# The first attention's projections read stacked fp16 high and low halves instead of fp32 operands

## The chip, the cores and the metric

The kernel runs on one core of one Trainium2 chip. Its engines work side by side, each through its own instruction stream, and meet at semaphores: TensorE (PE, matrix products, with its weight loads shown as PEld), VectorE (DVE), ScalarE (ACT), GpSimd (POOL), and SyncE (SP), which here only issues DMAs. The metric is the time of one execution of the whole program on the device, in microseconds (us); the less the better. Each kernel is judged by the median of several executions.

## The reference, cut to what matters

A small language-model tower works on 16 batches of 1024 tokens with 64 channels each: a convolution over gathered embeddings, a gated softmax attention, a mixture of experts, a second attention, a second mixture. Only the first attention is touched by the change. Its input is normalized twice, once outside and once inside:

```python
h = h + _L0_attn_ref(_layernorm(h, axis=-1), ...)

def _L0_attn_ref(node_features, ln_gamma, ln_beta, W_qkv, W_gate, b_gate, W_final, b_final):
    H, D = (8, 32)
    x = node_features
    normed = (x - mu) / jnp.sqrt(var + EPS) * ln_gamma + ln_beta
    q, k, v = jnp.split(normed @ W_qkv.T, 3, axis=-1)       # 8 heads of 32 each
    gate = jax.nn.sigmoid(to_heads(x @ W_gate.T + b_gate))
    scores = jnp.einsum('bhid,bhjd->bhij', q, k) * D ** (-0.5)
    attn = jax.nn.softmax(scores, axis=-1)
    out = jnp.einsum('bhij,bhid->bhjd', attn, v) * gate
    return x + out.transpose(0, 2, 1, 3).reshape(B, N, H * D) @ W_final.T + b_final
```

## The kernel before, in words

**Stages.** The program runs five stages one after the other; `emit_attention0` is the second. It treats one batch after the other, and a batch is 64 units (`UNITS`): 2 groups of 4 heads, 8 tiles of 128 queries, 4 heads. A unit u is

- "score" on PE (L653): two fp16 products of 512 columns into one slot of a ring of three PSUM tiles. Queries and keys are stacked, 96 rows deep, from fp16 high and low halves (`q_st`, `k_st`), so that one product has nearly the precision of fp32.
- the row maximum on DVE (L716, tile `nmax`), then the exponential on ACT (L766, tile `exps`), which frees the slot.

**Lagging work.** Eight units behind (`LAG`), PE multiplies the exponentials with the scaled values `vz` (the event "av", L667, tile `outT`), a quarter of a query tile after each score. `vz` is made by POOL (L797) from `v` and a reciprocal of DVE (L723) in the event "values", which comes at every unit with u % 4 == 2; the product of a query tile is asked for by PE two units later. At units 8 and 40 a group is finished ("out"): DVE multiplies `outT` with the gate (L728, `gated`), and PE must wait for that before it starts the next group's av.

**The preparation of the next items** is strewn between the units by three tables. Each key is the unit after which the event is put into every engine's stream: `OWN` (group 1 of this batch), `PREV` (the output projection "proj" of the batch before), `NEXT` (group 0 of the next batch). The events are

- "stage" (POOL, three operations L813 and L815 into `split_in0`, seen as `yn`) and "base" (POOL, two operations, L819 and L821): the normalizations of the next batch;
- "xT": PE transposes `yn` (L675), DVE applies gamma and beta while it copies (L734). Rows 64 to 127 of `xT` are the normed input, rows 0 to 63 the plain one;
- "q", "k", "gate": two fp32 products of 512 columns over 64 rows (L681) into a ring slot, read by ACT (L775, L779); "v": eight fp32 products of 128 columns (L687), read by DVE (L737). The profile shows every fp32 product as two instructions;
- "high_q", "low_q", "high_k", "low_k": POOL makes the fp16 high part (L803) and the rest (L808), and SP issues twelve DMAs per tensor (L621) into the stacks.

Each such product takes a ring slot like a score. What stands in one stream at unit u is done in that order: a POOL instruction that is put ahead of `vz` delays it by its whole length.

**Start.** Before the first batch `prep_events` does all NEXT events once with nothing to hide them; ahead of them DVE scales two small weights (L709, L710).

Of the kernel before, what the change touches and what calls it, by code (L numbers as in the profile page):

```python
# [29 lines left out]
P = 128  # L30
# [65 lines left out]
def attention0_weights(ctx, nc, wqkv, wgate, bgate, wfin, bfin, gamma, beta):  # L96
    w = Weights(ctx, nc, "a0")
    w.w_n = w.tensor("w_qkv", [P, 3 * HEADS * DH], (lambda t: t[LOWER, :], wqkv))
    w.w_y = w.tensor("w_gate", [P, HEADS * DH], (lambda t: t[UPPER, :], wgate))
# [57 lines left out]
def emit_identity(nc, ctx, ident):  # L157
    with nc.semaphore("ident_zero") as zeroed, nc.Block() as block:
        @block.gpsimd
        def _(pool):  # L160
            pool.memset(ident[:, :], 0.0).then_inc(zeroed, 1)
            pool.wait_ge(zeroed, 1)
            pool.affine_select(out=ident[:, :], in_=ident[:, :], compare_op=ALU.not_equal, fill=1.0,
                               base=0, pattern=[[-1, P]], channel_multiplier=1)
# [308 lines left out]
LAG = 8  # L473

# [9 lines left out]
NEXT = {22: ("stage", 0), 25: ("base", 0), 32: ("xT", 0), 40: ("q", 0), 43: ("high_q", 0), 44: ("low_q", 0),  # L484
# [14 lines left out]
def prep_events():  # L499
    return [Event("stage"), Event("base"), Event("xT"), Event("q"), Event("high_q"), Event("low_q"),  # L500
# [52 lines left out]
def emit_attention0(nc, h_sb, stats, ident, w):  # L553
    mean, r1, r2 = stats[:, 0, :], stats[:, 2, :], stats[:, 3, :]
    schedule = attention_schedule()
    with ExitStack() as ctx:
        sb = lambda name, shape, dt=F32: ctx.enter_context(nc.sbuf_tensor(name, shape, dt))
        w_n, w_y, w_f, b_g, b_f, aff = w.w_n, w.w_y, w.w_f, w.b_g, w.b_f, w.aff
        xT = sb("xT", [P, T])
        split_in = [sb(f"split_in{i}", [P, T]) for i in range(2)]  # L560
# [32 lines left out]
        staged = s("staged")  # L593
        copied = s("copied")
# [15 lines left out]
        def _(sp):  # L610
            def body(b, b_next, events):
                for e in events:
                    if e.kind not in ("low_q", "low_k"):
# [9 lines left out]
                split_done.settle(sp)  # L623
# [3 lines left out]
        def _(pe):  # L627
# [3 lines left out]
            pe.wait_ge(w_scaled.sem, w_scaled.take())  # L631

            def body(b, b_next, events):
                unread = 0
                for e in events:
                    if e.kind in READER:
# [40 lines left out]
                    elif e.kind in ("q", "k", "gate"):  # L677
                        col = e.n * P + (HEADS * DH if e.kind == "k" else 0)
                        weight, rows = (w_y, UPPER) if e.kind == "gate" else (w_n, LOWER)
# [1254 lines left out]
```

## Time and profile before

| What | us |
|---|---|
| median of 3 runs | 3123.66 (3121.32 to 3124.05) |
| the profiled execution, its own time | 3122.59 |
| its span, first to last instruction | 3120.7 |
| PE busy over the span | 2822.1 (90%) |
| DVE busy | 2142.4 (69%) |
| ACT busy | 2010.7 (64%) |
| POOL busy | 1099.3 (35%) |
| mean granted TensorE clock | 0.955 of full speed |

The span is what the profiler recorded of one execution, and the execution's own time is 1.9 us more. The busy shares are means over five unlike stages, so they don't tell what a change in one of them is worth. The first attention runs from about 246 us to 1758 us, and in it one batch follows the other with a period of 91.9 us. The rows below are taken from the batch whose first row maximum starts at 744.4 us, unless their heading says otherwise.

### The profile page before, as it was taken

Reading aid. Unit: us, or ns where it says so; the run is one execution under the profiler, and the core shown is the slowest. Engines: PE = TensorE matmul, PEld = TensorE weight load, DVE = VectorE, ACT = ScalarE, POOL = GpSimd, SP = SyncE. Lnnn points to the kernel's source line nnn. Section 1 sums busy time; section 2 is a strip of 40 time slices with the busy share of each in tenths; the row PEclk is TensorE's granted clock in tenths of the full one; section 3 lists DMA queues with packets and bytes.
Section 4 is the critical chain, followed back from the end, with each engine's and each line's share of the span. In section 5 each row is a group of like instructions: output and inputs, shape, how many; then the busy total and the mean of one; then the engine's idle time right before and its main releaser. Section 6 shows DMA issues by size and latency. Waiting matters only on the chain. (4 is left out here: it accounts for less than half of the span.)

```text
span 3120.7 us, 51201 instructions
## 1 busy us (share of the span) xinstructions
PE 2822.1 (90%) x19862; PEld 1147.9 (37%) x19862; DVE 2142.4 (69%) x3042; ACT 2010.7 (64%) x2973; POOL 1099.3 (35%) x1030
## 2 busy tenths in 40 slices
PE   6885999999999999999999589999997999999375
PEld 3442233333333333333333234444443454554221
DVE  3443988888898888898888854454443555555576
ACT  2233888888888888888888656666663433433153
POOL 5542233233233223223322234444443222222276
PEclk9996999999999999999999789999997999999687
DMA  7650111111111111111111000000000000000011
GB/s 190 177 148 21 42 42 30 30 40 33 28 40 40 26 35 40 25 35 40 32 29 41 1 1 1 0 0 0 0 0 1 1 0 0 0 0 0 7 52 49
DMA packets 59961, 99.70 MB, mean 32 GB/s; under 512 B 22849, under 2 KB 24002, under 8 KB 59906
## 3 DMA queue, kind: packets, MB, share of 16 engines
q1 hardware_dynamic: 48130, 56.99, 7.2%
q0 software_dynamic: 11776, 41.97, 4.6%
q8 instruction: 35, 0.57, 0.1%
q14 instruction: 20, 0.16, 0.0%
HBM read 44.37 MB, written 4.19 MB: 16 GB/s over the span
## 5 line engine op out<-in xcount | busy, mean ns | idle before, releaser
L716 DVE TENSOR_REDUCE nmax<-ring 128x1 f32<-128x1024 f32 x1024 | 1190.0, 1213 | 121.9 <-PE ring L653 120.8
L766 ACT ACTIVATE exps<-ring,nmax 128x1024 f32<-128x1024 f32 x1024 | 1140.3, 1114 | 201.2 <-DVE nmax L716 199.8
L667 PE MATMUL outT<-exps,vz 128*32 128x256 f32 x8192 | 640.6, 391 | 1.6 <-POOL vz L797 1.1
L653 PE MATMUL ring<-k_stack,q_stack 96*128 96x512 f16 x2048 | 619.1, 387 | 20.6 <-DMA k_stack<-split_lo 13.1
L797 POOL TENSOR_TENSOR vz<-v,rz 128x128 f32<-128x128 f32 x257 | 102.6, 399 | 1038.0 <-DVE rz L723 953.0
L1037 ACT ACTIVATE hid<-hps,b 128x1024 f32<-128x1024 f32 x256 | 283.3, 1113 | 178.6 <-PE hps L964 178.5
L667 PEld LDWEIGHTS outT<-exps,vz 128*32 128x32 f32 x8192 | 169.1, 108 | 419.0 <-issue 337.4
L1430 DVE TENSOR_SCALAR a<-sps 128x1024 f32<-128x1024 f32 x128 | 156.2, 1220 | 211.9 <-PE sps L1331 210.4
L1464 ACT ACTIVATE a<-a 128x1024 f32<-128x1024 f32 x128 | 135.3, 1057 | 253.6 <-DVE a L1430 253.6
L653 PEld LDWEIGHTS ring<-k_stack,q_stack 96*128 96x128 f16 x2048 | 120.7, 98 | 457.1 <-ACT exps L766 314.4
L985 PE MATMUL yps<-hid,w 128*64 128x512 f32 x1024 | 267.1, 600 | 5.9 <-ACT hid L1037 4.2
L1342 PE MATMUL ops<-a,v 128*128 128x512 f32 x512 | 243.5, 598 | 10.1 <-ACT a L1464 9.4
L1091 POOL TENSOR_TENSOR acc<-acc,term 128x512 f32<-128x512 f32 x112 | 142.5, 1272 | 270.4 <-DVE term L1218 270.4
L964 PE MATMUL hps<-xs,w1h 128*64 128x512 f16 x1024 | 198.9, 382 | 5.2 <-issue 5.2
L964 PE MATMUL hps<-xs,w1l 128*64 128x512 f16 x1024 | 198.7, 381 | 0.0
L766 ACT ACTIVATION_READ_ACCUMULATOR exps<-ring,nmax 128x1 f32 x1024 | 197.4, 193 | 0.0
L1218 DVE SCALAR_TENSOR_TENSOR term<-yps,b,wb 128x512 f32<-128x512 f32 x112 | 84.0, 750 | 117.4 <-PE yps L985 116.4
L244 POOL DMA_INDIRECT win<-in_table,idx x128 | 121.6, 950 | 88.5 <-PE psT L262 64.5
L681 PE MATMUL ring<-xT,w_qkv 64*128 64x512 f32 x256 | 131.8, 637 | 16.3 <-ACT exps L766 14.8
L262 PE MATMUL psT<-ident,win 128*128 128x128 f32 x640 | 93.5, 288 | 54.2 <-DVE winT L365 26.8
L1307 POOL TENSOR_TENSOR a_ql<-a_q,a_qh 128x1024 f16<-128x1024 f32 x16 | 42.0, 2627 | 282.1 <-DVE a_qh L1439 282.1
L365 DVE COPY winT<-psT 128x640 f32<-128x640 f32 x64 | 52.7, 823 | 126.6 <-PE psT L262 126.6
(238 smaller groups left out, 3728.0 us busy)
## 6 DMA issues: line engine op xcount, KB each, us to landing
q_stack<-split_hi SPq DMA_DIRECT2D x256, 64.0 KB, 2.0
k_stack<-split_hi SPq DMA_DIRECT2D x256, 64.0 KB, 2.0
q_stack<-split_lo SPq DMA_DIRECT2D x128, 64.0 KB, 2.0
k_stack<-split_lo SPq DMA_DIRECT2D x128, 64.0 KB, 2.0
out_h<-h SPq DMA_DIRECT2D x16, 256.0 KB
win<-in_table,idx POOLq DMA_INDIRECT x128, 3.9
w1f<-in_m_w SPq DMA_DIRECT2D x2, 512.0 KB
w<-in_m_w SPq DMA_DIRECT2D x1, 512.0 KB
```

The costliest lines, as they stand in the source:

```text
L653: last = nc.tensor.matmul(tile[:, j * HALF:(j + 1) * HALF], q_st[e.group][:, e.head, e.tile * P:(e.tile + 1) * P], k_st[e.group][:, e.head ...
L667: last = nc.tensor.matmul(outT[h * DH:(h + 1) * DH, quarter], vz[:, e.n % EG, h * DH:(h + 1) * DH], e_sb[:, e.n % EG, h, quarter], start=f ...
L681: last = nc.tensor.matmul(tile[:, j * HALF:(j + 1) * HALF], weight[rows, col:col + P], xT[rows, j * HALF:(j + 1) * HALF], start=True, stop ...
L716: nc.vector.tensor_reduce(nmax[:, e.head:e.head + 1], ring[e.slot][:, :], axis=AX.X, op=ALU.max, negate=True).then_inc(max_done.sem, 1)
L766: nc.scalar.activation(e_sb[:, k, e.head, :], tile[:, :], ACT.Exp, bias=nmax[:, e.head:e.head + 1], scale=1.0, accum_out=zsum[:, k, e.head ...
L964: last = nc.tensor.matmul(hps[ht % 2][half, cols], w1[:, ht, half], xs[par][:, cols], start=(n == 0), stop=(n == 1), skip_group_check=True)
L985: last = nc.tensor.matmul(yps[expert % 2][half * D:(half + 1) * D, :], w2_sb[:, ht, :], hid[ht % 2][:, half * HALF:(half + 1) * HALF], sta ...
L1037: nc.scalar.activation(hid[ht % 2][:, :], hps[ht % 2][:, :], ACT.Gelu, bias=b1_sb[:, ht:ht + 1], scale=1.0 / WS).then_inc(gelu_done.sem, 1)
L1091: step(nc.gpsimd.tensor_tensor(acc[:, :], acc[:, :], term[e % 2][:, :], ALU.add))
L1342: last = nc.tensor.matmul(ops_[:, cols], v_sb[par][:, m * P:(m + 1) * P], a_sb[m % 2][:, cols], start=(m == 0), stop=(m == TILES - 1), ski ...
L1430: nc.vector.tensor_scalar(a_sb[m % 2][:, :], sps[m % 2][:, :], 0.0, S1 ** -0.5, ALU.max, ALU.mult).then_inc(relu_done.sem, 1)
L1464: nc.scalar.activation(a_sb[m % 2][:, :], a_sb[m % 2][:, :], ACT.Square).then_inc(a_ready.sem, 1)
```

## The change

Six things change, all of them in the first attention.

- The weights `w_qkv` and `w_gate` are loaded into both halves of the partitions, scaled by 64 (`WSA`), and split by DVE into fp16 high and low parts (`wn_hl`, `wy_hl`), once, at the start. The factor 64 is taken out again in the scales of ACT's reads and in `w_fin`.
- Two new events, "high_x" and "low_x": POOL splits `xT` into an fp16 high and low part, in `split_hi0` and `split_lo0`, after DVE has made `xT` and drained.
- SP then issues four DMAs that stack these parts into `n_stack` and `y_stack`: 128 rows of high and low part.
- "q", "k" and "gate" become, for each 512 columns, two fp16 products over 128 rows (weights high, weights low) that accumulate in PSUM, so four instructions of fp16 in the place of four of fp32. "v" becomes sixteen fp16 instructions of 128 columns.
- PE waits for the four DMAs ahead of the next batch's first "q" in the place of the wait for DVE's read of `xT`.
- The table `NEXT` is rewritten: stage 22 to 21, base 25 to 23, xT 32 to 33, high_x 35 and low_x 36 new, q 40 to 43, high_q 43 to 45, low_q 44 to 46. The others stay where they were.

```diff
-NEXT = {22: ("stage", 0), 25: ("base", 0), 32: ("xT", 0), 40: ("q", 0), 43: ("high_q", 0), 44: ("low_q", 0),
+NEXT = {21: ("stage", 0), 23: ("base", 0), 33: ("xT", 0), 35: ("high_x", 0), 36: ("low_x", 0), 43: ("q", 0),
+        45: ("high_q", 0), 46: ("low_q", 0),
...
+                    if e.kind == "low_x":
+                        sp.wait_ge(split_done.sem, split_done.take())
+                        for dst, part, rows in ((n_st[LOWER, :], hi[0], LOWER), (n_st[UPPER, :], lo[0], LOWER),
+                                                (y_st[UPPER, :], hi[0], UPPER), (y_st[LOWER, :], lo[0], UPPER)):
+                            sp.dma_start(dst, part[rows, :]).then_inc(x_stacked.sem, 16)
...
+                        if e.kind == "q" and e.n == 0:
+                            pe.wait_ge(x_stacked.sem, x_stacked.take(4 * 16))
...
                         for j in range(2):
-                            last = nc.tensor.matmul(tile[:, j * HALF:(j + 1) * HALF], weight[rows, col:col + P],
-                                                    xT[rows, j * HALF:(j + 1) * HALF], start=True, stop=True)
+                            cols = slice(j * HALF, (j + 1) * HALF)
+                            for n in range(2):
+                                last = nc.tensor.matmul(tile[:, cols], weight[n][:, col:col + P], stack[:, cols],
+                                                        start=(n == 0), stop=(n == 1))
...
                         for t in range(TILES):
-                            last = nc.tensor.matmul(tile[:, t * P:(t + 1) * P], xT[D:P, t * P:(t + 1) * P],
-                                                    w_n[D:P, col:col + P], start=True, stop=True)
+                            for n in range(2):
+                                last = nc.tensor.matmul(tile[:, t * P:(t + 1) * P], n_st[:, t * P:(t + 1) * P],
+                                                        wn_hl[n][:, col:col + P], start=(n == 0), stop=(n == 1))
...
+            for full in (w_n, w_y):
+                nc.vector.tensor_scalar(full[:, :], full[:, :], WSA, None, ALU.mult).then_inc(w_chain.sem, 1)
+            dve.wait_ge(w_chain.sem, w_chain.take(3))
+            for full, (high, low) in ((w_n, wn_hl), (w_y, wy_hl)):
+                nc.vector.tensor_copy(high[:, :], full[:, :]).then_inc(w_chain.sem, 1)
+                dve.wait_ge(w_chain.sem, w_chain.take())
+                nc.vector.tensor_tensor(low[:, :], full[:, :], high[:, :], ALU.subtract).then_inc(w_scaled.sem, 1)
...
                             nc.vector.tensor_scalar(xT[:, :], tile[:, :], aff[:, 0:1], aff[:, 1:2], ALU.mult,
                                                     ALU.add).then_inc(free.sem, 1)
+                            dve.drain().then_inc(xT_ready.sem, 1)
...
+                    elif e.kind == "high_x":
+                        pool.wait_ge(xT_ready.sem, xT_ready.take())
+                        nc.gpsimd.tensor_tensor(hi[0][:, :], xT[:, :], one[:, :].to_broadcast([P, T]),
+                                                ALU.mult).then_inc(pool_done.sem, 1)
+                        pool.wait_ge(pool_done.sem, pool_done.take())
+                    elif e.kind == "low_x":
+                        nc.gpsimd.tensor_tensor(lo[0][:, :], xT[:, :], hi[0][:, :],
+                                                ALU.subtract).then_inc(split_done.sem, 1)
```

The first place is POOL in the loop over the batches, from the split of the keys of group 1 at units 18 and 20 to the "base" operations. Before, the rows are these (`vz` is the scaled value product of unit 22):

```order
L803 TENSOR_TENSOR split_hi<-split_in,one 128x1024
L808 TENSOR_TENSOR split_lo<-split_in,split_hi 128x1024
L797 TENSOR_TENSOR vz<-v,rz 128x128
L813 ISA
L813 REGISTER_ALU
L813 TENSOR_TENSOR split_in<-h,stats 128x8x64
L813 ISA
L813 TENSOR_TENSOR split_in<-split_in,stats 128x8x64
L815 ISA
L815 TENSOR_TENSOR split_in<-split_in,stats 128x8x64
L819 TENSOR_TENSOR h<-h,b_fin 128x512
L821 TENSOR_TENSOR h<-h,split_in 128x512
```

In the changed kernel the same place of POOL's stream, from the same split to "base", reads (L824 is the line of `vz`, L848 and L850 those of "stage"):

```order
L830 TENSOR_TENSOR split_hi<-split_in,one 128x1024
L835 TENSOR_TENSOR split_lo<-split_in,split_hi 128x1024
L848 ISA
L848 REGISTER_ALU
L848 TENSOR_TENSOR split_in<-h,stats 128x8x64
L848 ISA
L848 TENSOR_TENSOR split_in<-split_in,stats 128x8x64
L850 ISA
L850 TENSOR_TENSOR split_in<-split_in,stats 128x8x64
L824 TENSOR_TENSOR vz<-v,rz 128x128
L854 TENSOR_TENSOR h<-h,b_fin 128x512
L856 TENSOR_TENSOR h<-h,split_in 128x512
```

The three operations of "stage" have moved from behind the `vz` of unit 22 to ahead of it.

The second place is PE in the same loop at units 39 to 43, where the first group ends and the next batch's "q" is projected. Before (L681 is the projection, two fp32 products):

```order
L653 MATMUL ring<-k_stack,q_stack 128x512 x2
L681 MATMUL ring<-xT,w_qkv 128x512 x2
L653 MATMUL ring<-k_stack,q_stack 128x512 x4
L667 MATMUL outT<-exps,vz 32x256 x8
L653 MATMUL ring<-k_stack,q_stack 128x512 x2
L667 MATMUL outT<-exps,vz 32x256 x8
```

And in the changed kernel at the same place (L668 is the score, L682 the av, L698 the projection):

```order
L668 MATMUL ring<-k_stack,q_stack 128x512 x6
L682 MATMUL outT<-exps,vz 32x256 x8
L668 MATMUL ring<-k_stack,q_stack 128x512 x2
L682 MATMUL outT<-exps,vz 32x256 x8
L698 MATMUL ring<-n_stack,wn_hi 128x512
L698 MATMUL ring<-n_stack,wn_lo 128x512
L698 MATMUL ring<-n_stack,wn_hi 128x512
L698 MATMUL ring<-n_stack,wn_lo 128x512
L668 MATMUL ring<-k_stack,q_stack 128x512 x2
```

The "q" of the next batch has moved from between the scores 40 and 41 to behind the two double av groups.

## Rows read from the trace of the kernel before

**Rows 1.** One batch by windows: busy us (and instructions) by engine, PEclk, DMA, GB/s
```profile
744.40:836.30 91.90, 90.63 (x740) 30.00 (x737) 81.09 (x88) 79.92 (x135) 27.86 (x29) 1.00 0.14 34
```
**Rows 2.** Instructions grouped, window 744.4 to 836.3: xcount | busy us, mean ns | idle before, releaser
```profile
L766 ACT ACTIVATE exps<-ring,nmax 128x1024 f32<-128x1024 f32 x65 | 72.4, 1114 | 12.0 <-DVE nmax L716 11.9
...
L808 POOL TENSOR_TENSOR split_lo<-split_in,split_hi 128x1024 f16<-128x1024 f32 x4 | 8.5, 2132 | 0.3
```
**Rows 3.** Timeline, ACT: start us, us, instruction, [idle before <-releaser]
```profile
785.30 1.11 ACT L766 ACTIVATE exps<-ring,nmax 128x1024 f32<-128x1024 f32 x1 [2.20 <-DVE nmax L716]
...
788.83 1.11 ACT L766 ACTIVATE exps<-ring,nmax 128x1024 f32<-128x1024 f32 x1 [0.19 <-DVE nmax L716]
...
816.69 1.11 ACT L766 ACTIVATE exps<-ring,nmax 128x1024 f32<-128x1024 f32 x1 [0.74 <-DVE nmax L716]
```
**Rows 4.** Timeline, the next batch's "q" at units 40 and 41
```profile
801.92 1.98 PE L681 MATMUL ring<-xT,w_qkv 64*128 64x512 f32 x4 [0.44 <-ACT exps L766]
802.87 1.22 DVE L728 SCALAR_TENSOR_TENSOR gated<-gate,outT 128x1024 f32<-128x1024 f32 x1
...
803.84 1.04 PE L653 MATMUL ring<-k_stack,q_stack 96*128 96x512 f16 x4
...
804.48 2.35 DVE L716 TENSOR_REDUCE nmax<-ring 128x1 f32<-128x1024 f32 x2 [0.39 <-PE ring L653]
...
805.74 1.11 ACT L766 ACTIVATE exps<-ring,nmax 128x1024 f32<-128x1024 f32 x1 [0.63 <-DVE nmax L716]
```
**Rows 5.** Timeline, "v" of group 1 at unit 27
```profile
780.82 2.05 PE L687 MATMUL ring<-w_qkv,xT 64*128 64x128 f32 x16
...
782.91 1.23 DVE L737 COPY v<-ring 128x1024 f32<-128x1024 f32 x1 [1.05 <-PE ring L687]
```
**Rows 6.** Timeline, PE, router of the later mixture: full fp16 weights, 8 columns moved
```profile
1804.45 0.17 PE L954 MATMUL side<-wrl,xs 128*128 128x8 f16 x1
1804.47 0.17 PE L953 MATMUL side<-wrh,xs 128*128 128x8 f16 x1
```
**Rows 7.** Timeline, "values" and "stage" at units 22 to 25
```profile
775.99 0.17 DVE L723 RECIPROCAL rz<-zsum 128x4 f32<-128x4 f32 x1
...
776.24 0.40 POOL L797 TENSOR_TENSOR vz<-v,rz 128x128 f32<-128x128 f32 x1
...
776.59 1.04 POOL L813 TENSOR_TENSOR split_in<-h,stats 128x512 f32 x1
776.77 0.64 PE L667 MATMUL outT<-exps,vz 128*32 128x256 f32 x8
...
779.04 1.04 POOL L815 TENSOR_TENSOR split_in<-split_in,stats 128x512 f32<-128x512 f32 x1 [0.18 <-POOL split_in L813]
...
779.57 1.11 ACT L766 ACTIVATE exps<-ring,nmax 128x1024 f32<-128x1024 f32 x1
```
**Rows 8.** Timeline of the start, ahead of the first batch
```profile
255.94 7.16 PE L681 MATMUL ring<-xT,w_qkv 64*128 64x512 f32 x8 [1.53 <-DVE xT L734]
259.81 1.02 ACT L775 ACTIVATE split_in<-ring 128x1024 f32<-128x1024 f32 x1 [15.19 <-PE ring L681]
...
267.60 2.49 SPq L621 DMA_DIRECT2D q_stack<-split_lo  x4
```
**Rows 9.** DMA issues of the page: xcount, KB each, us to landing
```profile
q_stack<-split_hi SPq DMA_DIRECT2D x256, 64.0 KB, 2.0
```
**Rows 10.** Windows in the last stage, columns as in rows 1
```profile
2990.20:3000.30 10.10, 7.11 (x35) 2.41 (x32) 7.74 (x18) 5.04 (x8) 7.35 (x7) 1.00 0.15 52
3000.60:3003.70 3.10, 0.05 (x3) 0.04 (x2) 2.94 (x8) 0.82 (x2) 2.81 (x4) 1.00 0.22 85
3003.80:3007.10 3.30, 3.30 (x10) 1.47 (x12) 1.59 (x4) 1.88 (x3) 2.97 (x3) 0.50 0.29 80
3010.60:3014.00 3.40, 1.17 (x7) 0.37 (x5) 3.23 (x9) 1.60 (x3) 2.81 (x4) 1.00 0.25 89
3014.10:3017.40 3.30, 3.30 (x12) 1.25 (x10) 1.59 (x4) 1.11 (x1) 2.26 (x2) 0.50 0.17 57
```

More of the change, by code:

```diff
@@ L97, in attention0_weights @@
     w = Weights(ctx, nc, "a0")
-    w.w_n = w.tensor("w_qkv", [P, 3 * HEADS * DH], (lambda t: t[LOWER, :], wqkv))
-    w.w_y = w.tensor("w_gate", [P, HEADS * DH], (lambda t: t[UPPER, :], wgate))
+    w.w_n = w.tensor("w_qkv", [P, 3 * HEADS * DH], (lambda t: t[UPPER, :], wqkv),
+                     (lambda t: t[LOWER, :], wqkv))
+    w.w_y = w.tensor("w_gate", [P, HEADS * DH], (lambda t: t[UPPER, :], wgate),
+                     (lambda t: t[LOWER, :], wgate))
     w.w_f = w.tensor("w_fin", [P, GROUPS, D], (whole, wfin.rearrange("(g p) o -> p g o", p=P)))
@@ L162, in _ @@
             pool.wait_ge(zeroed, 1)
+            pool.sem_inc(zeroed, -1)
             pool.affine_select(out=ident[:, :], in_=ident[:, :], compare_op=ALU.not_equal, fill=1.0,
@@ L473 @@
 LAG = 8
+WSA = 64.0
 READER = {"score": "act", "q": "act", "k": "act", "gate": "act", "xT": "dve", "v": "dve", "proj": "dve"}
@@ L499, in prep_events @@
 def prep_events():
-    return [Event("stage"), Event("base"), Event("xT"), Event("q"), Event("high_q"), Event("low_q"),
+    return [Event("stage"), Event("base"), Event("xT"), Event("high_x"), Event("low_x"), Event("q"), Event("high_q"), Event("low_q"),
             Event("k"), Event("high_k"), Event("low_k"), Event("v"), Event("gate")]
@@ L559, in emit_attention0 @@
         xT = sb("xT", [P, T])
+        wn_hl = [sb(f"wn_{n}", [P, 3 * HEADS * DH], F16) for n in ("hi", "lo")]
+        wy_hl = [sb(f"wy_{n}", [P, HEADS * DH], F16) for n in ("hi", "lo")]
+        n_st = sb("n_stack", [P, T], F16)
+        y_st = sb("y_stack", [P, T], F16)
         split_in = [sb(f"split_in{i}", [P, T]) for i in range(2)]
@@ L593, in emit_attention0 @@
         staged = s("staged")
+        xT_ready = s("xT_ready")
+        x_stacked = s("x_stacked")
+        w_chain = s("w_chain")
         copied = s("copied")
@@ L622, in body @@
                                          part[h * DH:(h + 1) * DH, :]).then_inc(stacked[e.n].sem, 16)
-                split_done.settle(sp)
+                for q in (split_done,):
+                    q.settle(sp)
             turns(sp, body)
@@ L630, in _ @@
             w.wait(pe)
-            pe.wait_ge(w_scaled.sem, w_scaled.take())
+            pe.wait_ge(w_scaled.sem, w_scaled.take(2))
             def body(b, b_next, events):
-                unread = 0
                 for e in events:
@@ L678, in body @@
                         col = e.n * P + (HEADS * DH if e.kind == "k" else 0)
-                        weight, rows = (w_y, UPPER) if e.kind == "gate" else (w_n, LOWER)
+                        weight, stack = (wy_hl, y_st) if e.kind == "gate" else (wn_hl, n_st)
                         for j in range(2):
-                            last = nc.tensor.matmul(tile[:, j * HALF:(j + 1) * HALF], weight[rows, col:col + P],
-                                                    xT[rows, j * HALF:(j + 1) * HALF], start=True, stop=True)
+                            cols = slice(j * HALF, (j + 1) * HALF)
+                            for n in range(2):
+                                last = nc.tensor.matmul(tile[:, cols], weight[n][:, col:col + P], stack[:, cols],
+                                                        start=(n == 0), stop=(n == 1))
                         last.then_inc(item_done["act"].sem, 1)
@@ L698, in body @@
                         pe.drain().then_inc(sums_ended.sem, 1)
-                for q in (w_scaled, *slot_free.values(), out_free, vz_done, staged, *stacked):
+                for q in (w_scaled, *slot_free.values(), out_free, vz_done, staged, x_stacked, *stacked):
                     q.settle(pe)
@@ L775, in body @@
                         nc.scalar.activation(split_in[i][:, :], tile[:, :], ACT.Copy,
-                                             scale=(SCALE0, 1.0)[i]).then_inc(free.sem, 1)
+                                             scale=(SCALE0 / WSA, 1.0 / WSA)[i]).then_inc(free.sem, 1)
                         act.drain().then_inc(copied.sem, 1)
@@ L821, in body @@
                         nc.gpsimd.tensor_tensor(h, h, yn[:, :, 0:D], ALU.add).then_inc(staged.sem, 1)
-                for q in (rz_done, copied, pool_done):
+                for q in (rz_done, copied, xT_ready, pool_done):
                     q.settle(pool)
```

9 lines of the change are left out of this document (3 added, 6 removed).

## The prediction

> **What bounds the kernel now.** I read the windows first. In one batch of the first attention PE is busy for 90.63 of 91.90 us, DVE for 81.09 and ACT for 79.92 [rows 1]: PE has nearly no room, the two others have 11 to 12 us. Then the groups: of ACT's 12.0 us of waiting ahead of the exponentials, 11.9 are put down to the row maxima [rows 2], which in turn wait for PE. The timeline shows where: 2.20 us behind a "v", 0.63 behind a "q", 0.74 behind the "k" of unit 48, 0.19 behind a "gate" [rows 3, 4]. Between such items the exponentials follow each other at some 1.13 us without a gap. So a batch is 64 units at the pace of ACT and DVE, plus items at which PE is late. What PE saves is worth at most these waits.
>
> How soon a late score hurts is also in the rows. A score starts at 803.84, its maximum at 804.48, its exponential at 805.74: 0.64 and 1.26 us later [rows 4]. The slot comes back to PE about 1.26 us after the exponential's start. Three slots therefore take 3.16 us a round, against 3 x 1.13 = 3.39 us that ACT needs. The ring holds 0.2 us of cover, not more: a delay of PE, or of whatever PE waits for, comes out at ACT almost whole.
>
> **TensorE's part.** A "q" holds PE from 801.92 to 803.84, 1.92 us. The two scores behind it are four fp16 instructions of the form that a projection gets now, 1.04 us with the tail of the last one, so 0.43 us for two in a row [rows 4]. Changed: 4 instructions, 0.87 us, 1.05 us less for each of 6 items in a batch. A "v" holds PE for about 1.98 us in 16 instructions of 0.11 us, and DVE starts to copy 2.09 us after its start [rows 5]. For sixteen fp16 ones with a full weight load each I have a floor: full fp16 weights with 8 columns moved come every 0.02 to 0.03 us [rows 6]. So 128 columns are bound by their streaming, a quarter of 512, 0.054 us: 0.87 us, and DVE's copy starts 1.0 us earlier. Both ends: 0.027 us (nothing but loads) gives 0.4 us, 0.11 us (as fp32) gives nothing saved.
>
> The Trainium skill speaks against the "v" in "TensorE: Matmul & The Clock Gate", section LDWEIGHTS: a load takes its columns over 1.2, which is 107 ns for 128, whatever the depth; sixteen would be an estimated 1.7 us and "v" would win 0.3 instead of 1.0 us, some 20 us over the kernel. By that rule 3158 us instead of 3138. The loads of rows 6 are of 128 columns and come four times as often, so I go by them.
>
> **What ACT gets of it**, item by item in a batch, by what waits last:
> - q(1), unit 8: 0.4 us earlier, lost again by unit 12: PE has two double av groups there and is late by itself. 0.
> - k(1), unit 12: PE no longer last; ACT's own copy is. 0.9 us with what the projection behind it starts earlier.
> - v(1) and v(0), units 27 and 56: 0.8 and 1.0 us of the 2.20. What remains is DVE's own copy, 1.23 us, and a ring slot.
> - two gates: 0.2 us each, the wait of rows 3.
> - k(0), unit 48: 0.7 us.
> - q(0): a loss. Before, ACT's copy of "q" (1.0 us) ran beside DVE's "gated" (1.22 us) [rows 4], so both cost ACT 0.63 us of waiting. Now "gated" stands at unit 40, when ACT has nothing else, and the copy at 43, when DVE has nothing. Without "q", exponentials 41, 42 and 43 come up to 0.5 us earlier; then the copy puts 1.1 us on. Net 0.5 us later.
> - xT with its drain, now beside "proj": 0.1 us later (0 to 0.3; the drain has no row, the nearest is one instruction's tail).
>
> Sum: 0.9 + 0.8 + 1.0 + 0.4 + 0.7 - 0.5 - 0.1 = 3.2 us gained per batch.
>
> **What POOL takes.** "stage" now stands ahead of the `vz` of unit 22. In the trace the low half of "k" ends at 776.12, the reciprocal of unit 22 starts at 775.99, `vz` at 776.24, and PE's av starts at 776.77, at once behind its score; "stage" runs from 776.59 to 780.08, 3.49 us for three operations of 1.04 with two waits between them [rows 7]. In the new order it starts at about 776.1, ends at 779.6, `vz` ends at 779.94, and the av can start at 780.04: 3.3 us late. On PE everything stands behind that av. Score 25 follows 0.58 us later, its exponential 1.90 us after that: 782.52, where it was 779.57 [rows 7]. That is 2.95 us of delay, and nothing behind it wins it back, since ACT and DVE run at their own pace (bounds: 2.0, if POOL gets to "stage" 1 us earlier; 3.5, all of it). Per batch 3.2 - 2.95 = 0.3 us gained: the change's win and the reordering's loss nearly cancel.
>
> The rest is covered. high_x and low_x take 2.13 us each at most [rows 2], 4.3 us, between the `vz` of units 34 and 38, which are 4.6 us apart and found POOL idle. The four DMAs take SP 2.5 us [rows 8] and land 2.0 us after issue [rows 9], 128 KB each where the row has 64; they are there some 3 us ahead of the "q" at unit 43, which has been moved for that. If that cover went, PE would wait, one for one. DVE's seven weight operations (about 4 us) run beside "stage" and "base" of the start, 6 us of POOL. The two further weight loads go beside the embedding.
>
> **Once.** At the start nothing hides the new chain: 4.0 us of POOL, 2.5 us of issues, 2.0 us of landing, 0.1 us of drain, 8.6 us; at PE's half clock a fp16 "q" is read 2.1 us after its start, where it took 259.81 - 255.94 = 3.87 us [rows 8]: 1.8 less. 6.8 us later. The first batch, whose first twenty us also run at half clock, wins about 1.5 us more than the others; the last has no NEXT, so no stall, and wins 2.0 us.
>
> Sum so far, on the profiled execution's own 3122.6 us: + 6.8 - 15 x 0.3 - 1.5 - 2.0 = 3121.4 us. This execution is 1.1 us below the median of the runs shown, so 3122.5 as a median.
>
> **TensorE's clock** decides what is left. The new stall leaves PE idle from about 776.85 to 780.04, 3.2 us, 15 times, where before the attention had no such gap and ran at 2.4 GHz. In the last stage, 3.1 us in which PE works 0.05 us are followed by 3.3 us at 1.2 GHz (0.50), and so are 3.4 us in which it works 1.17 us; but 10.1 us with 7.11 busy stay at 1.00 [rows 10]. After the stall here PE has a full load and is late, and at half clock a unit takes it 2.2 us instead of 1.1, so 3.3 to 3.4 us at half speed cost 1.7 us of ACT. [...] I take 11 of 15 stalls, at 1.5 us: 16 us. Bounds: 0, and 15 x 3.4 = 51 us with twice the cold time. The skill's same page, section on HAM oscillation, says of a kernel that waits once per iteration that it pays the cold clock in every iteration; by that, all fifteen, 15 x 1.7 = 26 us, 3148 us.
>
> Forecast: 3122.5 + 16 = 3138 us.
>
> **Rivals.**
> - A, the clock holds: the stall is there, but 3.2 us are too short among full load. For it: stretches with some idle time keep the full clock [rows 10], and the load around the gap is denser here. 3122.5 us, no change (3117 to 3130).
> - B, faster: the late `vz` does not reach ACT, because POOL has run ahead: it decides if low_k of unit 20 ends more than 3.3 us ahead of the reciprocal of unit 22. Against it, rows 7: it ended at the reciprocal's time. Then 15 x 2.95 = 44 us come back and no clock falls: 3078 us; a share of it, up to 3117.
> - C, slower: the cold time lasts twice as long, as PE's load at half clock also has waits: 11 x 3.4 = 37 us, 3160 us. The "v" that wins only 0.3 us ends there too.
> - D, the stacks land late ahead of "q" at 43: by 1 us it would cost 15 us, 3153. The 3 us of cover speak against it.
>
> **How the numbers follow.** Forecast with 6 to 15 falls, 3130 to 3155: 0.48. A 0.25. B 0.15. C 0.08. D 0.04. Within 0.2% (3117.4 to 3129.9), which is about what a measurement of this kernel can tell from no change: A, 0.25; slower 0.60; faster 0.15. The range takes in A and most of C: 3112 to 3160.
>
> **What would show it.** POOL's timeline: `vz` of unit 22 starting 3.4 us behind its reciprocal, and PE waiting 3 us for it in each batch. PEclk of the attention below 1.00, in pieces behind these waits. ACT's wait behind a "v" down from 2.20 to 1.2 us. PE's projection items at 0.87 us. A batch of 91.6 us without a fall, 93 to 94 with one. First score 7 us later. The prediction is wrong if PE's wait for `vz` is short, if PEclk stays at 1.00, or if PE waits for `n_stack`.

## The result and the profile after

The changed kernel takes 3154.05 us (median of 4 runs, 3153.50 to 3155.24), the kernel before 3122.79 us beside it (4 runs, 3121.32 to 3124.05): a ratio of 1.0101, with an interval of 1.0083 to 1.0118. The kernel became 31.3 us slower. The profiled execution took 3153.5 us, its span 3151.7, at a mean granted clock of 0.941 (before 3120.7 and 0.955).

From the page of the changed kernel, first the engines, then PE's av products (count, busy us, mean ns, idle us before them and its releaser):

```profile
PE 2743.9 (87%) x19862; PEld 1085.3 (34%) x19862; DVE 2157.5 (68%) x3048; ACT 2002.2 (64%) x2973; POOL 1164.1 (37%) x1062
...
L682 PE MATMUL outT<-exps,vz 128*32 128x256 f32 x8192 | 664.8, 404 | 56.4 <-POOL vz L824 48.3
```

PE is busy for 78 us less than before, so the change did save TensorE work, and the kernel is slower all the same. The idle time ahead of these products is put down to POOL's `vz`: PE waited 48.3 us for it. The list of waits puts a number of waits and a median length to it (sum us, count, median us):

```profile
PE outT L682 <- POOL vz L824: 48.3, 18, 3.1
```

Of this, 46.6 us are the stall of unit 24, once in each of 15 batches. The windows of one batch of the changed kernel, in the columns of [rows 1]:

```profile
757.10:850.80 93.70, 86.36 (x740) 26.30 (x744) 81.65 (x88) 79.35 (x135) 31.84 (x31) 0.96 0.16 39
```

And windows that cut an earlier stretch, two stalls long, where the granted clock changes (from the stall of the first to behind the second fall of the second):

```profile
603.00:609.70 6.70, 5.71 (x30) 1.00 (x30) 2.53 (x3) 2.25 (x5) 3.69 (x5) 0.50 0.41 103
609.80:698.40 88.60, 81.27 (x716) 25.55 (x716) 79.11 (x84) 77.61 (x132) 29.75 (x30) 1.00 0.14 35
698.60:701.90 3.30, 3.30 (x20) 0.54 (x18) 2.03 (x2) 1.20 (x2) 1.52 (x2) 0.50 0.40 99
702.00:725.80 23.80, 21.75 (x196) 8.23 (x196) 21.62 (x24) 18.36 (x31) 5.58 (x6) 1.00 0.13 30
725.90:729.20 3.30, 3.30 (x26) 0.73 (x18) 2.70 (x4) 2.74 (x5) 0.40 (x1) 0.50 0.00 0
```

Against [rows 1] PE has 4.3 us less work, DVE and ACT have the same, and the batch is 1.8 us longer. The pieces show where: the clock is 0.50 (1.2 GHz) for 6.7 us from 603.0, then for 3.3 us from 698.6, and a second time in the same batch for 3.3 us from 725.9. Before, the whole batch stood at 1.00. This pattern goes through the kernel: a batch has either one fall of 6.8 us or two of 3.4, and the periods of the batches alternate between about 93.69 and 94.07 us. In all, 15 falls stand behind the stalls, eight of them of 6.8 us, and seven more behind the second place. The falls lie behind two places. The first is the stall, unit 24 of the batch at 693 us, on all engines:

```profile
693.71 0.17 DVE L749 RECIPROCAL rz<-zsum 128x4 f32<-128x4 f32 x1
693.78 1.04 POOL L848 TENSOR_TENSOR split_in<-h,stats 128x512 f32 x1
693.95 0.61 PE L668 MATMUL ring<-k_stack,q_stack 96*128 96x512 f16 x2
...
696.23 1.04 POOL L850 TENSOR_TENSOR split_in<-split_in,stats 128x512 f32<-128x512 f32 x1 [0.18 <-POOL split_in L848]
...
697.23 0.40 POOL L824 TENSOR_TENSOR vz<-v,rz 128x128 f32<-128x128 f32 x1
697.68 0.64 PE L682 MATMUL outT<-exps,vz 128*32 128x256 f32 x8 [3.12 <-POOL vz L824]
698.25 0.82 PE L668 MATMUL ring<-k_stack,q_stack 96*128 96x512 f16 x2
...
700.37 1.11 ACT L793 ACTIVATE exps<-ring,nmax 128x1024 f32<-128x1024 f32 x1 [3.02 <-DVE nmax L742]
```

The reciprocal is ready at 693.88, "stage" keeps POOL until 697.2, `vz` starts 3.35 us behind the reciprocal's end, where [rows 7] had it at once, and PE waits 3.12 us. The score that starts at 698.25 already takes 0.82 us for what took 0.61 at 693.95. The second place is PE at units 41 to 44 of the same batch, where "q" stood before and now doesn't:

```profile
722.87 0.61 PE L668 MATMUL ring<-k_stack,q_stack 96*128 96x512 f16 x2 [0.40 <-ACT exps L793]
...
724.06 0.61 PE L668 MATMUL ring<-k_stack,q_stack 96*128 96x512 f16 x2 [0.59 <-ACT exps L793]
...
725.17 1.36 PE L682 MATMUL outT<-exps,vz 128*32 128x256 f32 x16 [0.50 <-DVE gated L754]
```

Three waits of 0.4 to 0.6 us with two scores between them, and the clock falls at 725.9, in the middle of the av products behind them.

The spacing of the starts of the exponentials, taken unit by unit and averaged over batches 2 to 13 (counted from 0), says what each place costs. In us (e1, e2 and e3 are experiments, below):

| Units | before | after | e1 | e2 | e3 |
|---|---|---|---|---|---|
| 24–26 (stall) | 3.46 | 8.26 | 3.46 | 6.33 | 3.46 |
| 27–28 ("v") | 4.54 | 3.83 | 3.65 | 3.72 | 3.66 |
| 40–43 ("gated", "q") | 6.26 | 7.50 | 7.39 | 7.79 | 6.24 |
| batch of 64 units | 91.95 | 93.87 | 88.76 | 92.18 | 87.77 |

Over the attention, from its first to its last exponential, that makes 1464.7 us before and 1487.3 after: 22.6 us of the 31. The start makes 8.3 us: from the first operation of "stage" to the first exponential it was 37.7 us and is 46.0. The embedding ahead was 1.2 us shorter in this execution, the stages behind 1.3 us longer.

### The profile page after: what moved, and what is told of

It is laid out like the page before. It is cut to its first block and busy times, and to the rows that moved or that the text cites. A ratio compares the mean times of both kernels' runs of the same rounds, so it can differ in the third digit from the quotient of the medians.

```text
span 3151.7 us, 51384 instructions
## 1 busy us (share of the span) xinstructions
PE 2743.9 (87%) x19862; PEld 1085.3 (34%) x19862; DVE 2157.5 (68%) x3048; ACT 2002.2 (64%) x2973; POOL 1164.1 (37%) x1062
## 5 line engine op out<-in xcount | busy, mean ns | idle before, releaser
L682 PE MATMUL outT<-exps,vz 128*32 128x256 f32 x8192 | 664.8, 404 | 56.4 <-POOL vz L824 48.3
L668 PE MATMUL ring<-k_stack,q_stack 96*128 96x512 f16 x2048 | 640.9, 396 | 68.8 <-ACT exps L793 40.5
L824 POOL TENSOR_TENSOR vz<-v,rz 128x128 f32<-128x128 f32 x257 | 102.4, 399 | 952.7 <-DVE rz L749 875.1
L682 PEld LDWEIGHTS outT<-exps,vz 128*32 128x32 f32 x8192 | 172.8, 110 | 493.1 <-issue 383.9
L668 PEld LDWEIGHTS ring<-k_stack,q_stack 96*128 96x128 f16 x2048 | 123.5, 99 | 497.1 <-ACT exps L793 349.6
L1377 PE MATMUL ops<-a,v 128*128 128x512 f32 x512 | 243.5, 598 | 12.1 <-ACT a L1499 11.5
L830 POOL TENSOR_TENSOR split_hi<-split_in,one 128x1024 f16<-128x1024 f32 x64 | 121.1, 1893 | 56.1 <-ACTq L804 56.1
L835 POOL TENSOR_TENSOR split_lo<-split_in,split_hi 128x1024 f16<-128x1024 f32 x64 | 136.4, 2132 | 3.9
```

The lines of the kernel that those rows point to most:

```text
L668: last = nc.tensor.matmul(tile[:, j * HALF:(j + 1) * HALF], q_st[e.group][:, e.head, e.tile * P:(e.tile + 1) * P], k_st[e.group][:, e.head ...
L682: last = nc.tensor.matmul(outT[h * DH:(h + 1) * DH, quarter], vz[:, e.n % EG, h * DH:(h + 1) * DH], e_sb[:, e.n % EG, h, quarter], start=f ...
L835: nc.gpsimd.tensor_tensor(lo[i][:, :], split_in[i][:, :], hi[i][:, :], ALU.subtract).then_inc(split_done.sem, 1)
L1377: last = nc.tensor.matmul(ops_[:, cols], v_sb[par][:, m * P:(m + 1) * P], a_sb[m % 2][:, cols], start=(m == 0), stop=(m == TILES - 1), ski ...
```

## The experiments

In the expectations, S is the theory that POOL's new order ahead of `vz` costs a stall per batch, and that the falls of TensorE's clock behind it and at unit 41 cost as much again. The theories against it are named in each. The edits are against the changed kernel unless it is said otherwise; the kernel before, run beside them, had medians of 3121.83 us (beside e1 to e4), 3122.29 us (beside e5, e6 and e9) and, once, 3122.67 us (beside e10).

### Stage back behind the values: e1_stage22

```diff
-NEXT = {21: ("stage", 0), 23: ("base", 0), 33: ("xT", 0), 35: ("high_x", 0), 36: ("low_x", 0), 43: ("q", 0),
+NEXT = {22: ("stage", 0), 25: ("base", 0), 33: ("xT", 0), 35: ("high_x", 0), 36: ("low_x", 0), 43: ("q", 0),
```

> The changed kernel (3154.1 us) with 'stage' back at unit 22, behind that unit's scaled values, and 'base' back at 25; all else as changed. Theory S: 'stage' ahead of the values stalls TensorE by 3.1 us in 15 batches; exp 24 to exp 27 take 4.8 us more a batch than before the change, 2.95 of it the wait and 1.9 TensorE's half clock behind it. Gone with it: 15 x 4.8 = 72 us, so 3082 us; no wait of TensorE for vz above 0.5 us. Rival N: the loss sits in the new work itself (the wait for n_stack, four more DMAs, two more POOL operations a batch) and the stall is only where it shows: 3140 us or more.

Measured: 3083.61 us, ratio to before 0.9878 (0.9862 to 0.9895). Two numbers of a table turn 1.0% slower into 1.2% faster. Timeline at unit 24:

```profile
765.47 0.40 POOL L824 TENSOR_TENSOR vz<-v,rz 128x128 f32<-128x128 f32 x1
765.83 1.04 POOL L848 TENSOR_TENSOR split_in<-h,stats 128x512 f32 x1
766.00 0.64 PE L682 MATMUL outT<-exps,vz 128*32 128x256 f32 x8
```

`vz` is first again, and PE doesn't wait. Units 24 to 26 are back at 3.46 us. The clock holds there in all batches; it still falls at unit 40 in five of them, as the windows of a batch with such a fall and the next without one show:

```profile
735.80:825.40 89.60, 85.36 (x744) 26.48 (x736) 81.57 (x88) 79.39 (x135) 31.84 (x31) 0.98 0.17 41
825.40:913.50 88.10, 83.83 (x740) 26.11 (x736) 81.40 (x88) 79.18 (x134) 31.83 (x31) 1.00 0.17 42
```

A fall at unit 40 costs 1.43 us (batches of 89.60 us with one against 88.17 without). A batch without one is 91.95 - 88.17 = 3.78 us shorter than before: that is what the fp16 projections are worth.

### The stall with PE kept busy: e2_fill24

```diff
+                        if c == 0 and e.n == 4 and b_next is not None:
+                            for _ in range(14):
+                                nc.tensor.matmul(outT[:, 0:HALF], zeros[:, :], n_st[:, 0:HALF], start=False,
+                                                 stop=False, skip_group_check=True)
```

PE multiplies with weights of zero while it waits for `vz`, which adds nothing to `outT`.

> The changed kernel with TensorE kept at work through the stall: ahead of the av of unit 24 (where it waits for vz) 14 fp16 products of 512 columns with zero weights, accumulated into outT, 3.0 us; the wait and POOL's order stay. Theory S with the clock caused by the idle stretch: granted clock stays at 1.00 behind unit 24, the wait's own 2.95 us stay, 15 x 1.9 = 28 us come back, 3126 us. Rival C1: the clock does not follow the idle stretch (or products with zero weights do not count as work): 3154 us and the falls stay. Rival C2: the 14 products end later than vz and cost as much as they save: 3150 us or more.

Measured: 3123.48 us (ten runs), ratio to before 1.0005 (0.9996 to 1.0015). Unit 24:

```profile
867.18 3.19 PE L678 MATMUL outT<-n_stack,zeros 128*128 128x512 f16 x14
870.02 0.40 POOL L830 TENSOR_TENSOR vz<-v,rz 128x128 f32<-128x128 f32 x1
870.47 0.64 PE L687 MATMUL outT<-exps,vz 128*32 128x256 f32 x8
871.04 0.60 PE L669 MATMUL ring<-k_stack,q_stack 96*128 96x512 f16 x2
872.95 1.11 ACT L799 ACTIVATE exps<-ring,nmax 128x1024 f32<-128x1024 f32 x1 [2.80 <-DVE nmax L748]
```

The stall is as long as ever (ACT waits 2.80 us), but the gap on PE is filled and the score behind takes 0.60 us, full clock. No fall at unit 24 is left, ten are at unit 40. Units 24 to 26 take 6.33 us: of the 4.80 us that the place costs the changed kernel, 2.87 are the wait itself (6.33 - 3.46) and 1.93 the clock (8.26 - 6.33). Counted on to unit 39, against e2's batches, the clock of this place costs 2.55 us with a fall of 6.8 us and 1.52 with one of 3.4. Had the stall alone or the fp16 work made the loss, the time would have stayed at 3154; 30.6 us came back, with the falls at unit 40 still there.

### The old places with the new events: e3_q40

```diff
-NEXT = {21: ("stage", 0), 23: ("base", 0), 33: ("xT", 0), 35: ("high_x", 0), 36: ("low_x", 0), 43: ("q", 0),
-        45: ("high_q", 0), 46: ("low_q", 0),
+NEXT = {22: ("stage", 0), 25: ("base", 0), 32: ("xT", 0), 33: ("high_x", 0), 35: ("low_x", 0), 40: ("q", 0),
+        43: ("high_q", 0), 44: ("low_q", 0),
```

> The changed kernel with stage 22, base 25, xT 32, high_x 33, low_x 35, q 40, high_q 43, low_q 44: the order of before with the two new events put in. Theory S: 3082 us as with 'stage' at 22 alone, and beside it the copy of q runs under 'gated' again (0.6 us a batch) and TensorE no longer runs nearly empty at units 41 and 42, so the second fall of the clock (1.3 us in every other batch) goes: 15 x 1.25 = 19 us, 3063 us. Rival Q: the stacks are not there at unit 40, TensorE waits for n_stack 0.5 to 1.5 us a batch, 3075 to 3090 us, no better than q at 43.

Measured: 3070.1 us, ratio 0.9827 (0.9811 to 0.9843). Timeline at unit 40 ("gated" on DVE beside ACT's copy):

```profile
789.71 0.39 PE L698 MATMUL ring<-n_stack,wn_hi 128*128 128x512 f16 x1 [0.65 <-DMA y_stack<-split_lo]
...
790.40 1.21 DVE L754 SCALAR_TENSOR_TENSOR gated<-gate,outT 128x1024 f32<-128x1024 f32 x1
791.62 1.01 ACT L802 ACTIVATE split_in<-ring 128x1024 f32<-128x1024 f32 x1
792.78 1.11 ACT L793 ACTIVATE exps<-ring,nmax 128x1024 f32<-128x1024 f32 x1
```

Units 40 to 43 are back at 6.24 us, and the falls of unit 40 are gone. The stacks do arrive 0.65 us behind PE here, but PE has room at this place, and ACT goes on to its next exponential without a wait. So the move of "q" to 43 bought nothing. Against e1 13.5 us were won; the time is 7 us above the 3063 expected. The batches of the middle gained 0.99 us each. Against e1's batches without a fall it is 0.40 us (88.17 to 87.77: 0.55 at units 40 to 43, a part of it lost again by unit 47), and the other 0.6 are the falls; over the attention, which has a fall of its own in the last batch here, it is 11.4 us (1412.3 to 1400.9).

### The kernel before with stage at 21: e4_before_stage21

Against the kernel before, fp32 projections and all:

```diff
-NEXT = {22: ("stage", 0), 25: ("base", 0), 32: ("xT", 0), 40: ("q", 0), 43: ("high_q", 0), 44: ("low_q", 0),
+NEXT = {21: ("stage", 0), 23: ("base", 0), 32: ("xT", 0), 40: ("q", 0), 43: ("high_q", 0), 44: ("low_q", 0),
```

> The kernel before (fp32 projections) with only 'stage' 22 to 21 and 'base' 25 to 23. Theory S: the same stall and the same half clock, 15 x 4.8 = 72 us, 3195 us. Rival P: TensorE is so late by itself in the fp32 kernel that part of the wait is hidden in it: 3160 us or less. Rival N (the stall comes from the new work): 3123 us.

Measured: 3229.09 us, ratio 1.0344 (1.0327 to 1.0361), 34 us above the expectation. The waits, and windows ahead of, in and behind one fall:

```profile
PE outT L667 <- POOL vz L797: 47.7, 17, 3.1
```

```profile
410.00:416.30 6.30, 3.80 (x32) 0.81 (x30) 5.36 (x6) 6.30 (x11) 5.85 (x5) 1.00 0.41 104
416.50:443.60 27.10, 26.66 (x118) 9.38 (x118) 11.48 (x12) 10.85 (x19) 3.67 (x6) 0.50 0.10 25
443.80:489.00 45.20, 44.46 (x365) 14.58 (x364) 40.16 (x44) 38.29 (x64) 11.16 (x12) 1.00 0.14 36
```

The wait is the same, 3.1 us; the fall behind it is not. It lasts from 3.4 to 27.3 us here, at most 6.8 in the changed kernel. In the 27.1 us shown PE is busy for 26.66 and DVE for 11.48: the whole kernel runs at PE's half pace. A batch costs 6.35 us more than before, 4.80 at units 24 to 26 and the rest at units 27 to 31. So the reordering by itself costs 107 us on the fp32 kernel, and 70 us on the changed one (3154.05 - 3083.61).

### Both idle places filled: e5_fill24_41 and e6_stage22_fill41

e5 has the products of e2 and, in the scores of units 41 and 42, five more products with zero weights each; e6 has these alone, on e1.

```diff
+                        busy = b_next is not None and e.n in (41, 42)
...
-                                                    start=True, stop=True)
+                                                    start=True, stop=not busy)
+                            for _ in range((2, 3)[j] if busy else 0):
+                                last = nc.tensor.matmul(tile[:, j * HALF:(j + 1) * HALF], zeros[0:3 * DH, :],
+                                                        k_st[e.group][:, e.head, 0:HALF], start=False, stop=_ == (1, 2)[j])
```

> The changed kernel with TensorE kept at work both in the stall of unit 24 (14 zero-weight fp16 products, as in the run before, 3123.5 us) and at units 41 and 42, where 5 zero-weight fp16 products (1.1 us) are accumulated into each of the two scores. Theory S with the second fall caused by the nearly empty TensorE around unit 41: no fall at unit 40 to 43 in any batch, where 10 of 15 batches had one; at 1.4 us each 14 us come back, 3109 us. Rival: the second fall has another cause (a fixed rhythm of the clock): it stays, and the 10 extra products only cost: 3123 to 3135 us.

> 'stage' at 22 and 'base' at 25 (3083.6 us, q at 43), with the 5 zero-weight products in each of the scores 41 and 42. Theory S: the five falls at unit 40 go, 5 x 1.4 = 7 us, 3076 us; what is left against the order with q at 40 (3070 us) is the serial copy of q, 0.55 us x 15 = 8 us. Rival: the falls stay, 3084 us or more.

Measured: e5 3123.11 us (ten runs), 1.0003 (0.9994 to 1.0013); e6 3084.33 us, 0.9881 (0.9865 to 0.9898). Neither is faster than the kernel it was built on; they miss their expectations of 3109 and 3076 by 14 and 8 us. The windows of e5, one batch and the attention whole:

```profile
744.00:835.80 91.80, 88.67 (x768) 28.49 (x760) 81.51 (x88) 79.42 (x135) 31.88 (x31) 1.00 0.16 40
...
290.00:1740.00 1450.00, 1400.05 (x11976) 445.24 (x11974) 1292.01 (x1379) 1260.55 (x2128) 491.80 (x483) 1.00 0.16 39
```

The clock is at 1.00 throughout, but for what is left of the start's fall until 299 us; e6 has no fall at unit 40 either. So the half of the theory that says where the falls come from holds, and a fixed rhythm of the clock is out. The batches are all 91.83 us, where e2 had 91.1 without a fall and 92.57 with one. The products stand in the scores, delay them and cost 0.7 us a batch: 15 x 0.7 = 10.5 us against ten falls x 1.43 = 14 us. Between first and last exponential 3.7 us were won (1460.3 to 1456.6), and the medians don't show it. I had taken the products for free because PE had idle time there, and they were not: a row maximum waits for the score that they lengthen.

### Gates behind the values: e9_pair

On e3; "gate" follows "v" in the same unit, 27 and 56, in tables of their own.

```diff
-        27: ("v", 1), 29: ("gate", 1)}
+        27: ("v", 1)}
...
+OWN_GATE = {27: ("gate", 1)}
+NEXT_GATE = {56: ("gate", 0)}
...
+        for table, wanted in ((OWN, u < UNITS), (OWN_GATE, u < UNITS), (PREV, has_prev), (NEXT, has_next),
+                              (NEXT_GATE, has_next)):
```

> The order with q at 40 (3070.1 us), with each gate put directly behind its v (unit 27 and unit 56, in the place of 29 and 58), so that VectorE's copy of v and ScalarE's read of the gate run side by side, as 'gated' and q do. Theory S: an item that only one of the two engines reads costs its full time unless one of the other engine stands beside it; v and gate together now take 2.54 us above the pace, together they should take 2.0: 30 x 0.5 = 15 us, 3055 us. Rival: two ring slots in a row taken by items leave one for the scores, the next score comes late and the pair costs as much as before or more: 3070 us or more.

Measured: 3061.35 us (3060.79 to 3062.84), ratio 0.9812 (0.9795 to 0.9828). It is the fastest here, 1.9% under the kernel before and 2.9% under the change.

```profile
765.58 1.23 DVE L769 COPY v<-ring 128x1024 f32<-128x1024 f32 x1
765.60 0.39 PE L703 MATMUL ring<-y_stack,wy_hi 128*128 128x512 f16 x1
...
766.68 1.11 ACT L811 ACTIVATE gate<-ring,b_gate 128x1024 f32<-128x1024 f32 x1
...
768.70 1.11 ACT L798 ACTIVATE exps<-ring,nmax 128x1024 f32<-128x1024 f32 x1 [0.91 <-DVE nmax L747]
```

ACT now reads the gate while it waits for the row maximum that stands behind DVE's copy of "v". Units 27 to 31 take 7.75 us (e1 and e3 7.95), and so do units 56 to 60; a batch takes 0.47 us less than e3's in all, 7 us over the kernel. That is half of the 15 us expected, and 3061 misses the expected 3055 by 6.

### The start without the weights' split: e10_no_split

On e9; DVE writes zeros into the four weight tiles and leaves out the scaling and the splitting, so q, k, v and gate are projected with zero weights.

```diff
-            for full in (w_n, w_y):
-                nc.vector.tensor_scalar(full[:, :], full[:, :], WSA, None, ALU.mult).then_inc(w_chain.sem, 1)
-            dve.wait_ge(w_chain.sem, w_chain.take(3))
+            dve.wait_ge(w_chain.sem, w_chain.take(1))
...
-                nc.vector.tensor_copy(high[:, :], full[:, :]).then_inc(w_chain.sem, 1)
-                dve.wait_ge(w_chain.sem, w_chain.take())
-                nc.vector.tensor_tensor(low[:, :], full[:, :], high[:, :], ALU.subtract).then_inc(w_scaled.sem, 1)
+                nc.vector.memset(high[:, :], 0.0)
+                nc.vector.memset(low[:, :], 0.0).then_inc(w_scaled.sem, 1)
```

> The last kernel (q at 40, gates behind v, 3061.4 us) without VectorE's scaling and splitting of the weights at the start: the fp16 parts are filled with zeros instead, so queries, keys, values and gates are those of zero weights. One look at the start only. Theory: VectorE's six operations (7.5 us, 245.2 to 252.7, where about 4 us were expected) and GpSimd's 'stage' and 'base' beside them slow each other; without them 'base' takes 1.27 and 1.27 us again in the place of 1.58 and 1.86, and xT starts 8.2 us after 'stage' in the place of 9.7. Rival: the longer 'base' has another cause (the longer list of DMAs, or the first operations after the switch of blocks are slow): 9.7 us stays.

One run: 3062.24 us, which says nothing against e9's range. The start is what it was for. First the changed kernel, from its "stage" at 245.06 us on:

```profile
245.20 1.40 DVE L730 TENSOR_SCALAR w_qkv<-w_qkv 128x768 f32<-128x768 f32 x1
...
247.68 1.35 DVE L733 CAST wn_hi<-w_qkv 128x768 f16<-128x768 f32 x1
248.58 1.58 POOL L854 TENSOR_TENSOR h<-h,b_fin 128x512 f32<-128x512 f32 x1
...
250.23 1.86 POOL L856 TENSOR_TENSOR h<-h,split_in 128x512 f32<-128x512 f32 x1
...
250.89 1.35 DVE L733 CAST wy_hi<-w_gate 128x256 f16<-128x256 f32 x1
...
252.27 0.42 DVE L735 TENSOR_TENSOR wy_lo<-w_gate,wy_hi 128x256 f16<-128x256 f32 x1
...
252.80 1.94 PE L690 MATMUL ring<-ident,split_in 128*128 128x128 f32 x8 [17.34 <-DVE wy_lo L735]
```

Then e10:

```profile
252.52 1.26 POOL L856 TENSOR_TENSOR h<-h,b_fin 128x512 f32<-128x512 f32 x1
...
253.86 1.26 POOL L858 TENSOR_TENSOR h<-h,split_in 128x512 f32<-128x512 f32 x1
...
257.35 1.34 DVE L762 TENSOR_SCALAR xT<-ring,aff 128x1024 f32<-128x1024 f32 x1 [6.72 <-PE ring L695]
```

POOL's two "base" operations take 1.26 us each when DVE leaves them alone, 1.58 and 1.86 when it doesn't. On DVE the cast of 256 columns beside POOL takes 1.35 us, as long as the cast of 768 columns, and it ends when POOL does; the subtraction of 256 columns right behind it, with POOL idle, takes 0.42. So the weights' chain lasts 7.5 us (245.20 to 252.70), PE starts the transposes behind the last of it, and `xT` comes 9.7 us behind "stage"; it is 8.15 us in e10 and 8.2 in the kernel before. The first exponential comes 44.2 us behind "stage" in e10, 46.0 in the changed kernel.

The Trainium skill, "GPSIMD Engine Reference", section Specifications, says that GpSimd shares its SBUF interfaces with VectorE, and that the two contend when VectorE runs a two-port mode or reads two SBUF inputs. The trace agrees for POOL, whose 1.26 us grew to 1.58 and 1.86. For DVE it points the same way, but no run has one of these operations both alone and beside POOL.

## Why the prediction missed

The direction and the place were right, and 3154 lies in the range; but the forecast was 15 us of loss over the execution's own time, and 31 were measured. The step that failed is the one on TensorE's clock, "11 of 15 stalls, at 1.5 us: 16 us". It measured about 41. That the total missed by 16 and not by 25 is luck: what ACT gets had been put 9 us too low over 15 batches, and what the first batch wins 2 us too low.

- **The clock, at the stall.** All 15 stalls dropped it, not 11. No run shows a gap of this length on PE in the attention that leaves the clock up: it is 15 of 15 in e4 too. Eight of the falls lasted 6.8 us, not 3.4. A fall of 3.4 us cost 1.52 us, close to the 1.5 predicted, one of 6.8 us 2.55 (the changed kernel against e2): 7 x 1.52 + 8 x 2.55 = 31 us. I had taken the length for fixed from [rows 10], and the kernel before itself speaks against it: PE waited 3.79 us there from 3027.7 us on, and the fall behind that wait lasted twice as long as those of [rows 10]. Its windows:

```profile
3027.70:3031.00 3.30, 0.01 (x1) 0.00 (x0) 3.20 (x8) 0.44 (x1) 3.02 (x4) 1.00 0.21 79
3031.10:3037.80 6.70, 6.31 (x16) 2.01 (x16) 4.78 (x11) 3.31 (x6) 4.59 (x5) 0.50 0.13 39
```

The bound "twice the cold time" did stand in the prediction, but as a rival with a chance of 0.08. The Trainium skill, "TensorE: Matmul & The Clock Gate", section on HAM oscillation, describes a kernel that waits once in every iteration and pays the cold clock in every iteration. The trace agrees, with 15 of 15. The 26 us that the prediction worked out for that case were nearer to the 31 than my 16.

- **The clock, at unit 41.** Seven more falls of 3.4 us behind units 41 and 42, 1.43 us each, 10 us. The prediction had the facts in hand: it says itself that "gated" now stands at unit 40 without the "q" beside it, and never asks what PE does then. An item taken from PE's stream leaves a hole; its cost was looked for on ACT alone.
- **The stall.** 2.95 us predicted from [rows 7], 2.87 measured at units 24 to 26 and 2.93 over the batch (91.10 of e2 against 88.17 of e1, both without a fall); `vz` 3.35 us late for 3.4. Between e1 and the changed kernel, a batch with one fall of 6.8 us is 5.5 us longer (2.93 + 2.55) and one with two falls 5.9 (2.93 + 1.52 + 1.43). Seven of each, less the 1.43 of each of e1's five falls, make 72.6 us, and the first batch makes 2.3: 74.9, where the two attentions differ by 75.0.
- **What ACT gets.** 3.2 us a batch predicted, 3.78 measured (before against e1 without a fall), 9 us more over 15 batches, which hid a part of the clock's miss. By item, predicted and measured: "q" of group 1 0 and 0.0 (0.49 gained at units 8 and 9, 0.47 lost at 10 and 11, as argued); "k" of group 1 0.9 and 0.81; the "v"s 0.8 and 0.9, 1.0 and 0.97; "k" of group 0 0.7 and 0.75; the gates 0.2 each and 0.4 each, the largest miss; "q" of group 0 -0.5 and -0.55.
- **The "v" on PE.** 0.87 us predicted for sixteen products. The timeline of PE in the changed kernel, the second, third and the last of the sixteen, and the score behind:

```profile
610.51 0.22 PE L705 MATMUL ring<-wn_lo,n_stack 128*128 128x128 f16 x1
610.57 0.22 PE L705 MATMUL ring<-wn_hi,n_stack 128*128 128x128 f16 x1
...
611.29 0.22 PE L705 MATMUL ring<-wn_lo,n_stack 128*128 128x128 f16 x1
611.35 0.60 PE L668 MATMUL ring<-k_stack,q_stack 96*128 96x512 f16 x2
```

They come 0.057 us apart on the mean, 0.91 us in all from 610.44, and DVE starts its copy 1.11 us behind the first, where it was 2.09 [rows 5]. The spacing is about a quarter of the 0.22 us at which the products of 512 columns follow each other, so they are bound by their 128 columns, as read from [rows 6]. The Trainium skill, "TensorE: Matmul & The Clock Gate", section LDWEIGHTS, puts a load of 128 columns at P / 1.2, 107 ns. The profile shows each of these loads at 0.10 us, which agrees; but they start as close to each other as the products and overlap, so that the estimate of 1.7 us for sixteen, one load behind the other, does not come true. The measurement decides.

- **The start.** +6.8 predicted, +8.3 measured. The difference is `xT`, 1.6 us later than before with respect to "stage", which I had not moved since DVE's weight operations were to run beside "stage" and "base"; they do, but POOL's operations take longer beside them, and DVE's, which I had costed at 4 us, took 7.5. PE starts the transposes 0.1 us behind DVE's last and 0.7 behind POOL's. The read of the first "q" came 2.0 us after its start, at half clock, for 2.1 predicted.
- **The stacks.** PE didn't wait for them at unit 43, as predicted; rival D is out, and e3 shows that they may even come 0.65 us late at unit 40 without a cost.
- **First and last batch.** The first won 2.1 us and the last 2.3 against the kernel before; 0.3 + 1.5 and 2.0 were predicted. The first one's 2.1 is what is left after its own cold fall of 2.6 us (91.74 against 89.14 in e2). It won more than expected in part because the start's half clock reached 11.5 us into it, and 16.4 us in the kernel before.
- **The rivals.** A, the clock holds, is out: it fell 22 times in the attention. B, POOL runs ahead, is out: PE waited 3.1 us in each batch. C, twice the cold time, had a part of the mechanism, and its 37 us for a clock term of 41 come from other counts: more stalls, about half of them long, and a place that it didn't know of. D's 3153 us is the measured time by chance alone, since PE waited for no stack.

What stays open is why the cold time comes as one fall of 6.8 us in eight batches and as two of 3.4 us in seven, by turns; and why e4's last up to 27.3 us. The runs show both and don't settle either. Nor does a run separate the gates' extra 0.2 us each.

## What to carry to other kernels

When an edit reorders one engine's stream, write down for every moved item both what now stands behind it and what the place that it left looks like on TensorE: here a 3.5 us item put ahead of a 0.4 us one cost some 44 us of waiting and 31 of clock, and the hole where a 1 us projection had been cost 10 more. A fall can be longer than the next one in the same trace, so its length is read from every fall that the trace has. With the moved items back in their old places the same change gains 52 us (e3), and 61 with the gates moved too (e9). A gap on TensorE that recurs once per iteration is to be priced with a fall each time, and filling the gap with products proves the clock's part, but pays only if they delay nothing that waits.

## What the runs showed of the hardware

- A gap of 3.1 us on PE (2.9 in one batch) dropped the granted clock in 15 of 15 cases in the changed kernel, and in 15 of 15 in e4. A place with three waits of 0.4 to 0.6 us and two scores between them saw it fall in 7 of 15 batches; with the same three waits in e1 and e2 it was 5 and 10. With products of zero weights in both places (e5) it held in all 15, so products without a use can keep it up.
- A fall lasts 3.4 or 6.8 us in the changed kernel and up to 27.3 us in the fp32 one with the same gap, where PE was busy for 26.66 of 27.10 us at 1.2 GHz before it rose: a busy PE does not get the full clock back at once.
- Fp32 work of DVE and POOL in SBUF at the same time slowed POOL: 1.26 became 1.58 and 1.86 us. On DVE a 256-column cast beside POOL took 1.35 us, as long as one of 768 columns, and a subtraction of 256 columns without POOL 0.42; no run has the same cast alone, so how much DVE lost stays open.
